# Decoder layer on one core: the first batch's self-attention moved into the weight set-up, its normalisations on ScalarE, grid values in bf16, and the down-projection added ahead of the gate product

**Profile.** The page is one execution under the profiler, slowest core; times in us unless marked ns, Lnnn a source line. Parts: engine busy times, 40 slices in busy tenths (PEclk is TensorE's granted clock), DMA queues, the critical chain, the costliest instruction groups (busy, mean ns, idle before and its releaser), DMA issues.

```text
span 1626.6 us, 31184 instructions
## 1 busy us (share of the span) xinstructions
PE 1372.0 (84%) x11267; PEld 792.3 (49%) x11344; DVE 1152.6 (71%) x2475; ACT 859.4 (53%) x2098; POOL 546.8 (34%) x494
## 2 busy tenths in 40 slices
PE   0223999889998899889998999889988899889987
PEld 0112665445544565445544564455544564455533
DVE  8995555885569656985679555985579556975577
ACT  2542564556635664556635564556635664556622
POOL 5883100660037201660047201660047201750055
PEclk9999999999999999999999999999999999999999
DMA  6321000000010000000010000000010000000001
GB/s 199 98 78 39 1 2 14 21 14 15 2 27 15 20 1 15 21 14 14 2 27 14 21 1 17 18 19 9 2 27 14 21 2 27 8 21 2 2 0 26
DMA packets 25285, 36.07 MB, mean 22 GB/s; under 512 B 2480, under 2 KB 10672, under 8 KB 25136
## 3 DMA queue, kind: packets, MB, share of 16 engines
q1 hardware_dynamic: 25136, 34.09, 7.8%
HBM read 25.69 MB, written 8.39 MB: 21 GB/s over the span
## 4 chain that ended last, share of the span: by engine, by line
PE 43%; DVE 32%; ACT 7%; issue 6%; POOL 3%; DMA 0%; SPq 0%; ACTq 0%; POOLq 0%; DVEq 0%
PE psum L1103 9%; PE psum L1120 9%; PE psum L529 8%; DVE top L812 6%; PE psum L1141 5%; DVE inter L838 4%; PE psum L1157 4%; DVE q L808 3%; PE psum L1106 3%; ACT p L957 3%; DVE nmx L762 2%; DVE top L815 2%; DVE stats L498 2%; DVE x_f L511 2%; DVE tmp L585 1%
## 5 line engine op out<-in xcount | busy, mean ns | idle before, releaser
L762 DVE TENSOR_REDUCE nmx<-psum 128x2 f32<-128x1024 f32 (+3 forms) x256 | 210.7, 823 | 167.0 <-PE psum L1106 166.3
L506 POOL TENSOR_TENSOR rstd<-var_eps,minus_half 128x1 f32<-128x1 f32 x96 | 58.2, 610 | 794.2 <-DVE var_eps L500 793.9
L957 ACT ACTIVATE p<-psum,nmx 128x384 f32<-128x384 f32 (+3 forms) x512 | 265.8, 527 | 64.0 <-DVE nmx L762 42.9
L775 DVE COPY pt<-psum 128x512 f32<-128x512 f32 (+3 forms) x256 | 124.7, 487 | 129.1 <-PE psum L1120 127.5
L1120 PE MATMUL psum<-ident,p 128*128 128x128 f32 x1280 | 204.8, 281 | 12.5 <-ACT pt L981 6.9
L1103 PE MATMUL psum<-k_f,q_f 32*128 32x512 f32 (+3 forms) x1024 | 206.9, 480 | 5.8 <-ACT p L957 5.3
L696 POOL TENSOR_TENSOR inter<-inter,rscale 128x512 f32<-128x512 f32 x128 | 140.1, 1095 | 143.7 <-DVE rscale L846 134.1
L1203 PE MATMUL psum<-wd_sb,iq_t 128*128 128x512 bf16 x483 | 135.3, 394 | 35.9 <-DVE x_res L855 29.3
L1120 PEld LDWEIGHTS psum<-ident,p 128*128 128x128 f32 x1280 | 138.6, 140 | 53.4 <-issue 19.0
L981 ACT COPY pt<-psum 128x512 f32<-128x512 f32 (+3 forms) x256 | 109.2, 426 | 97.8 <-PE psum L1120 95.5
L1181 PE MATMUL psum<-wg_sb,xq_t 128*128 128x512 bf16 x504 | 134.7, 391 | 20.3 <-DVE inter L838 20.3
(11 more groups left out here) (104 smaller groups left out, 2372.3 us busy)
## 6 DMA issues: line engine op xcount, KB each, us to landing
x_in<-in_x_dram SPq DMA_DIRECT2D x32, 256.0 KB, 4.0
out_dram<-x_res SPq DMA_DIRECT2D x64, 128.0 KB, 2.4
w_raw<-in_w_gate_dram SPq DMA_DIRECT2D x16, 256.0 KB, 2.8
w_raw<-in_w_up_dram SPq DMA_DIRECT2D x16, 256.0 KB, 3.1
w_raw<-in_w_down_dram SPq DMA_DIRECT2D x16, 256.0 KB, 3.9
ctx_in<-in_ctx_t_dram SPq DMA_DIRECT2D x8, 256.0 KB, 2.8
wq_raw<-in_wq_t_dram SPq DMA_DIRECT2D x1, 1024.0 KB, 8.4
wo_sb<-in_wo_t_dram SPq DMA_DIRECT2D x1, 1024.0 KB, 10.1
```

The source lines that it names most:

```text
L762: dve.tensor_reduce(nmx2[:, u % UNITS, 2 * pr:2 * pr + 2], where(("scores2", oc, qt, pr))[:, :, 0:(qt + 1) * P], AX_X, ALU.max, negate=Tru ...
L775: free(dve.tensor_copy(pt2[:, hh, 0:m], where(label)[:, 0, 0:m]), label)
L957: ins = act.activation(p2[:, (4 * u + hh) % P2_RING, 0:m], where(label)[:, hh % 2, 0:m], ACT.Exp, bias=nmx2[:, u % UNITS, hh:hh + 1], accu ...
```

**Old kernel.**

- median of 3 runs: 1630.95 us (1624.5 to 1632.29)
- the profiled execution: its time, its span: 1628.43 us, 1626.6 us
- TensorE matmul busy: 1372.0 us (84%)
- VectorE busy: 1152.6 us (71%)
- ScalarE busy: 859.4 us (53%)
- GpSimd busy: 546.8 us (34%)
- chain that ended last, share of the span: PE 43%, DVE 32%, ACT 7%, issue 6%, POOL 3%

**Reference program.**

```python
x = x + attn(layernorm(x))                       # 16 heads, segments of 128, every second row
x = x + xattn(layernorm(x), ctx, Wq, Wkv, Wout)  # 16 heads, causal
x = x + ffn(layernorm(x), w_gate, w_up, w_down)

def attn(x):                     # per segment and head: g = rows of the head's parity, 64 x 32
    p = softmax(g @ g.T / sqrt(32))
    ...                          # p @ g goes back to the rows that it came from, zeros elsewhere

def ffn(x, w_gate, w_up, w_down):
    inter = silu(q_act(x) @ q_w(w_gate).T) * (q_act(x) @ q_w(w_up).T)
    return q_act(inter) @ q_w(w_down).T

def q_w(w):                      # blocks of 32: a power of two as scale, 1 fraction bit, at most 6
    ...
```

**Modification.** The first batch's self-attention goes into the 16 set-up steps, one part of a tile in each step; both of its normalisations (before the self-attention and before the cross-attention) are done by ScalarE in three instructions. All its PSUM users take slot C1, and the turned weights have one bank where they had two. x, the context and the key and value weights are loaded after the first three steps' weights. The grid values are written in bf16 (w_grid) and clipped in place. The block scales are kept for 4 steps, not 16. In the feed-forward network take_down stands ahead of gated in its step. In the second block the first batch has only the last five steps left (head).

```diff
+SCALES = 4
...
+def first_step(j):
+
+    t, part = divmod(j, 4)
+    return ([("xT1", t)], [("scores1", t, 0), ("scores1", t, 1)], [("v", t)], [("out1", t)])[part]
...
-            plan[("T", "C1")[turn[0] % 2]].append(label)
+            plan[("T", "C1")[turn[0] % 2] if b else "C1"].append(label)
...
-            ("w_clip", [P, 2, 3, D], F32), ("w_q", [P, 2, 3, D], BF16),
...
+            ("w_sum", [P, 3, D], F32), ("w_grid", [P, 2, 3, D], BF16), ("w_q", [P, 2, 3, D], BF16),
...
-        def turned_of(n):
-            return psum[:, 6 + n % 2, 0:256].bitcast(BF16)
+        def turned_of():
+            return psum[:, 6, 0:256].bitcast(BF16)
...
+        def normalise_first(act, dst, t, p):
+
+            k = (p - 1) * T + t
+            act.wait_ge(S[f"rstd{p}_ready"], t + 1)
+            act.mul(less_mean[:, k:k + 1], moments[:, k, 0:1], -1.0).then_inc(S[f"less_mean{p}_ready"], 1)
+            act.wait_ge(S[f"less_mean{p}_ready"], t + 1)
+            act.activation(first_shift[:, k:k + 1], less_mean[:, k:k + 1], ACT.Identity,
+                           scale=rstd[:, k:k + 1]).then_inc(S[f"first_shift{p}_ready"], 1)
+            act.wait_ge(S[f"first_shift{p}_ready"], t + 1)
+            if p == 1 and t >= 2:
+                until_filled(act, ("out1", t - 2))
+            act.activation(dst, x_in[:, t, :], ACT.Identity, bias=first_shift[:, k:k + 1],
+                           scale=rstd[:, k:k + 1]).then_inc(S[f"xn{p}_ready"], 1)
...
             def _(sp):
-                for a in range(2):
-                    load_x(sp, 0, a)
+                for j in range(RAW):
+                    load_weights(sp, j)
+                load_x(sp, 0, 0)
                 sp.dma_start(ctx_in[:], ctx_t[0]).then_inc(ctx_loaded, 16)
+                sp.dma_start(wkv_raw[:], wkv_t).then_inc(wkv_loaded, 16)
+                load_x(sp, 0, 1)
...
             def _(pool):
...
+                attend_pool(pool, 0, 0)
+                for j in range(STEPS):
+                    scaled_back(j)
+                    if j + 2 < STEPS:
+                        scaled_rows(j + 2)
+                    if j >= 2:
+                        attend_pool(pool, 0, j - 1)
+                attend_pool(pool, 0, 4 * T - 1)
+                attend_pool(pool, 0, 4 * T)
...
             def _(dve):
...
+                    sum_done = count(dve.scalar_tensor_tensor(out=total, in0=magic, scalar=W_ROUND, in1=y,
+                                                              op0=ALU.add, op1=ALU.add))
+                    if j == 0:
+                        attend_vector(dve, link, 0, 0)
...
+                    if j >= 2:
+
+                        dve.wait_ge(wq_ready, j - 1)
+                    rounded_done = count(dve.scalar_tensor_tensor(out=grid, in0=magic, scalar=W_ROUND, in1=total,
+                                                                  op0=ALU.add, op1=ALU.subtract, reverse1=True))
...
+                    dve.wait_ge(w_chain, rounded_done)
+                    dve.tensor_scalar(grid, grid, W_MAX, -W_MAX, ALU.min, ALU.max).then_inc(wclip_ready, 1)
+                    if j + 1 < STEPS:
+                        exponents(j + 1)
+                    if later:
+                        inverse(j + 2, top_done)
+                    if j == 1:
+                        low_ctx(dve, 0)
+                    if j == 2:
+                        dve.wait_ge(w_high, 1)
+                        dve.tensor_tensor(wkv_hl[:, 1], wkv_raw[:], wkv_hl[:, 0].bitcast(F32),
+                                          ALU.subtract).then_inc(wkv_ready, 1)
+                    if j >= 3:
+                        attend_vector(dve, link, 0, j - 1)
+
+                attend_vector(dve, link, 0, 4 * T - 1)
+                dve.wait_ge(w_high, 2)
+                dve.tensor_tensor(wq_hl[:, 1], wq_raw[:], wq_hl[:, 0].bitcast(F32), ALU.subtract).then_inc(consts_done, 1)
+                attend_vector(dve, link, 0, 4 * T)
...
             def _(pe):
                 for j in range(STEPS):
+                    for label in first_step(j):
+                        if label == ("v", 0):
+                            pe.wait_ge(wkv_ready, 1)
+                        attend_product(pe, label)
                     pe.wait_ge(wq_ready, j + 1)
                     for m in range(3):
-                        if 3 * j + m >= 2:
-                            pe.wait_ge(w_stored, 3 * j + m - 1)
+                        if 3 * j + m:
+                            pe.wait_ge(w_stored, 3 * j + m)
...
             def _(act):
...
+                    if j == 0:
+                        high_ctx(act, 0)
+                        normalise_first(act, xn1[:, 0, :], 0, 1)
+                    if j % 4 == 0:
+                        take_xt1(act, j // 4)
+                    if j % 4 == 1:
+                        exps1(act, j // 4)
+                    if j % 4 == 2:
+                        take_v(act, j // 4)
+                    if j % 4 == 3 and j > 4:
+                        normalise_first(act, xn[:, j // 4 - 1, :], j // 4 - 1, 2)
...
+                    if j % 4 == 3 and j // 4 + 1 < T:
+                        normalise_first(act, xn1[:, (j // 4 + 1) % 2, :], j // 4 + 1, 1)
...
+                normalise_first(act, xn[:, T - 1, :], T - 1, 2)
...
                     for i in range(P1_STEPS):
+                        if i % 4 == 3 and i > 4:
+                            take_down(b * T + i // 4 - 1)
                         if i < CHUNKS:
                             gated(b * CHUNKS + i)
-                        if i % 4 == 3 and i > 4:
-                            take_down(b * T + i // 4 - 1)
```

More of the change, by code:

```diff
@@ new lines, in until_values, with part_of, by_head, chain @@
+        def until_values(eng, u):
+            oc, qt = units[u]
+            if qt == LAST_QT:
+                until_filled(eng, ("outT", oc))
+            else:
+                eng.wait_ge(S["values_done"], (T - 1) * oc + place[qt] + 1)
+        P1_STEPS = 4 * T + 5
+        dve_links = [0]
+        STATS_AT = {2: 2, 6: 3}
+        def part_of(i):
+            return divmod(i - 1, 4)
+        def by_head(ap):
+            return ap.rearrange("p (h d) -> p h d", h=H)
+        def chain(eng, signal, n):
+            def link(ins):
+                n[0] += 1
+                ins.then_inc(signal, 1)
+                eng.wait_ge(signal, n[0])
+            return link
@@ new lines, in three, with load_x @@
+        def three(pe, dst, pairs, stop=True):
+            terms = [(w[i], x[j]) for i, j in ((0, 0), (0, 1), (1, 0)) for w, x in pairs]
+            for n, (w, x) in enumerate(terms):
+                last = pe.matmul(dst, w, x, start=(n == 0), stop=(stop and n == len(terms) - 1))
+            return last
+        def load_x(sp, b, a):
+            for e in range(2):
+                sp.dma_start(x_in[e * HALF:(e + 1) * HALF, 2 * a:2 * a + 2, :],
+                             x_dram[b, e, :, 2 * a:2 * a + 2, :]).then_inc(x_loaded[a], 16)
@@ new lines, in attend_pool @@
+        def attend_pool(pool, b, i):
+            t, part = part_of(i)
+            g = b * T + t
+            if part == 2 and 0 <= t < T:
+                until_freed(pool, ("out1", g))
+                pool.tensor_tensor(x_in[:, t, :], tmp1[:, t % 2, :], x_in[:, t, :],
+                                   ALU.add).then_inc(S["x1_ready"], 1)
+            if i == 0:
+                power(pool, 1, b * T)
+            if part == 1 and 0 <= t < T - 1:
+                power(pool, 1, g + 1)
+            if part == 3 and 0 <= t < T:
+                power(pool, 2, g)
@@ new lines, in low_ctx, with attend_vector @@
+        def low_ctx(dve, b):
+            dve.wait_ge(S["ctx_high"], b + 1)
+            dve.tensor_tensor(ctx_hl[:, 1, :], ctx_in[:], ctx_hl[:, 0, :].bitcast(F32),
+                              ALU.subtract).then_inc(S["ctx_ready"], 1)
+        def attend_vector(dve, link, b, i):
+            t, part = part_of(i)
+            g = b * T + t
+            if i == 0:
+                dve.wait_ge(x_loaded[0], 32 * (b + 1))
+                moments_of(dve, link, x_in[:, 0, :], 1, b * T)
+                if b:
+                    low_ctx(dve, b)
+            if i == 1 and b:
+                dve.wait_ge(S["rstd1_ready"], b * T + 1)
+                normalise(dve, xn1[:, 0, :], x_in[:, 0, :], 1, b * T).then_inc(S["xn1_ready"], 1)
+            if part == 1 and 0 <= t < T - 1:
+                dve.wait_ge(x_loaded[(t + 1) // 2], 32 * (b + 1))
+                moments_of(dve, link, x_in[:, t + 1, :], 1, g + 1)
+            if part == 2 and 0 <= t < T - 1 and b:
+                dve.wait_ge(S["rstd1_ready"], g + 2)
+                normalise(dve, xn1[:, (t + 1) % 2, :], x_in[:, t + 1, :], 1, g + 1).then_inc(S["xn1_ready"], 1)
+            if part == 2 and 0 <= t < T:
+                for r in range(2):
+                    until_freed(dve, ("scores1", g, r))
+                link(dve.tensor_reduce(sum1[:, t % 2, :], e1[:, t % 2].rearrange("p r (c k) -> p c r k", k=HALF),
```

(108 more changed lines are left out.)

237 lines of the change are left out of this document (59 added, 178 removed).

**Predicted.** VectorE was taken to pace the set-up: 40 - 16 + 8 - 3, about 29 us less, 27 taken because of the loads; the reordered addition gives 11 more. Forecast 1593 us, range 1572 to 1611.

**After the run.** Run time went down by 1.7%.

| | before | changed |
|---|---|---|
| median | 1629.25 us (4 runs) | 1600.1 us (1598.43 to 1602.48, 4 runs) |
| span of the profiled execution | 1626.6 us | 1600.6 us |
| start of the first score product | 188.47 us | 167.25 us |

The kernel became faster: the ratio of the times is 0.9828, with a 95% interval of 0.9809 to 0.9847, which is 25 to 31 us. In the two profiled executions 21.2 us of the 26.0 lie ahead of the first score product and 4.8 us behind it.

What follows compares the result with a forecast made beforehand.

Steps and rivals of the forecast that it cites:

- The stage taken away: First batch's self-attention stage after the set-up: 40 of its 49 us go, some 8.5 us stay.
- VectorE sets the set-up's pace: Set-up loop of 16 steps, 7.29 us each: VectorE has no idle time to hide the added work.
- The single bank for the turned weights: Strongest counter-case: it and attention's waits stretch each set-up step by 3 us; with starved gate product, 1642 us; slower 0.03.
- The clip in bf16: VectorE's clip in the set-up loop shrinks from 0.96 us to about half, 8 us over 16 steps.
- The cost of the set-up: What the set-up gives back: 16 us of VectorE work, less 8 for the clip, plus 3 tail and 2 loads.
- VectorE's attention work: Statistics and row sums with scaling added to VectorE's set-up: some 4 us a tile, 16 us in all.
- a tail: Last tile's statistics and normalisation, after the set-up's last clip, add some 3 us.
- the loads: Loads of x now stand ahead of the fourth step's weights, so 27 us is taken instead of 29.
- The reordered addition: Feed-forward: adding ahead of the gate product frees the down-projection's bank about 2 us earlier, winning 11 of 29 us.
- the 80% that the prediction took: VectorE's assumed busy share in the feed-forward part, where the gate product would come 0.6 us later.

**Why the prediction was right, and where its sum was off.**

**The main cause.** The kernel before did the first batch's self-attention in a stage of its own, in which every engine waited in turn for the others: 48.9 us from the end of the weight set-up to the first score product of the cross-attention. The change does it inside the set-up, and that gap is 9.2 us. It bought these 39.7 us with a set-up that ends 18.5 us later, so 21.2 us are left, and the reordered addition in the feed-forward network (VectorE adds the down-projection to x ahead of the gate product) gives 5 to 8 us on top. With the set-up part alone the kernel took 1607.87 us, with the reordering alone 1621.57 us, against 1629.68 us of the kernel before beside them: 21.8 and 8.1 us, where both together gave 29.15 us. The prediction named this cause and this direction, and its time, 1593 us in a range of 1572 to 1611, was 7 us too low.

**The stage taken away, said to be 40 us: right.** The trace shows 39.7 us. What the prediction kept of the stage, 8.5 us for turning the normalised tiles and the first two projections, measures 9.2 us.

**VectorE sets the set-up's pace, so its added work is paid in full: right, but for the end.** Steps of the changed loop take 6.89 us without attention work, 7.89 us with a tile's statistics, 8.87 us with its row sum and scaling; one step took 7.29 us before. In the last steps VectorE waits for ScalarE, and one tile's statistics cost nothing there. Time that VectorE loses early is found again at the end: with the query and output weights loaded later the first score product came 4.3 to 5.1 us earlier. The single bank for the turned weights, feared to stretch every step by 3 us, held GpSimd up once, in the last step, by less than 0.1 us beyond the clip for which it waited anyway.

**The clip in bf16, said to save 8 us: right in kind, 6.4 us in size.** The 6.4 us are 16 times the fall of one clip. It fell from 0.96 to 0.56 us, not to half. With the f32 buffers put back alone the clip took 0.96 us again and the first score product came 6.3 us later in the profiles; the medians, 1605.51 and 1601.14 us, differ by 4.4 us. The Trainium skill, VectorE: DVE Perf Modes, section "Mode 4×_2P — both tricks at once", has this operation at four results a cycle with 16-bit operands; the trace shows the fall, and that part of the 0.96 us did not halve with the type.

**The cost of the set-up, said to be 13 us net: the step that failed, it is 18.5 us.** The sum was 16 us for VectorE's attention work, less 8 for the clip, 3 for a tail and 2 for the loads. One term was missing and one too small.
- The two subtractions that make the low parts of the context and of the key and value weights moved into the loop, and the sum had no term for them. They take 2.90 and 3.43 us there, on the engine that sets the pace; the first of them takes 0.68 us in the later batches. Each starts about 1.1 us into a scaling of 3.42 us on GpSimd and ends 0.55 and 1.08 us after it. Moved so that the first starts with 1.8 us of a shorter scaling left and the second with GpSimd idle, they took 2.36 and 1.21 us, and the time from the reading of the fourth step's weights to the first score product fell from 137.7 to 134.6 us; the kernel took 1596.41 us. The Trainium skill, SBUF — State Buffer, section "Who interferes with whom", says that a VectorE instruction with two SBUF inputs contends with a GpSimd instruction that reads SBUF, and under "SBUF: two separate sides" that whichever starts first holds the shared pair for the whole instruction; the trace agrees with it, by these end times.
- The loads of x, the context and the other weights stand ahead of the fourth step's weights. The sum took 2 us for that; VectorE waits 7.23 us there (6.82 us in a second profile), where the kernel before did not wait, and the fourth step starts 5.05 us later. With 2 MB of these loads, the query and output weights, put behind, the wait was 2.35 us, and the kernel took 1597.93 us.

The rest of the 18.5 us is the attention work itself, about 11 us in the loop by the step times above, and 1.6 us of tail, less 5.6 us that the shorter clips give back from the fourth step on. The prediction had 16 us for the attention work and 3 us for the tail, so these were too dear by 6 us, and by luck this covered more than half of what the subtractions and the loads cost beyond the sum, 6.3 and 3 us. The tail also holds a third collision: GpSimd's last addition to x began 0.05 us after VectorE's subtraction for the query weights and took 3.37 us in place of 1.27, with the last tile's statistics waiting for it.

**The reordered addition, said to give 11 of 29.3 us: it gave 5 to 8.** TensorE waited 29.3 us for the addition that frees the down-projection's bank. With the reordering alone the time fell by 8.1 us (5 to 9 by the interval), 5.0 us of it measured behind the first score product in the traces. The wait did go to zero, but TensorE waited 31.4 us more elsewhere: for GpSimd's scaled values (25.4 to 40.8 us), for the gate product's bank (20.3 to 24.3 us), for the next batch's head (3.8 to 15.8 us). Between the gate products of chunks 3 and 15 of the first batch VectorE is busy for 94% of the time, 50.30 of 53.6 us, not the 80% that the prediction took, so an earlier addition is a later gate product. This stretch became 0.4 us longer, and only behind it, where VectorE has room, 1.1 us were won, 0.7 us in all.

What the prediction had nowhere is TensorE's clock. Behind the last gate product TensorE stands idle for about 2.1 us, and in the kernel before the clock then fell in each of the first seven batches (a mean granted clock of 0.90, once 0.80, over 17 us; where it was read in slices of 1 us, 0.50, that is 1.2 GHz, for about 3 us). With the reordering alone it stayed at 1.00, 2.4 GHz, in five of the seven. A batch took 180.9 to 181.2 us before where the clock fell only there, 181.06 us with the reordering where it fell there too, and 180.2 to 180.5 us where it stayed up. So in those batches the gain came with the clock and not with the wait that was taken away. It fits that TensorE's matmuls took 1362.0 us in place of 1372.0, while the waits told above grew by 2.1 us in sum.

**What stays open.** Why the clock falls less often with the new order is not shown: the idle time ahead of the fall is as long. Where it fell differs between executions too: in the profile with the f32 buffers, which has the new order, it stayed up in only two of seven batches, and 1436.1 us passed behind the first score product, where the other profiles with this order have 1433.0 to 1434.1 us and the two with the old order 1437.4 and 1438.1 us. Nor was it tried what the set-up's normalisations on ScalarE give by themselves, or the query weights' subtraction at another place in the tail.

**What to carry to other kernels.**

A stage in which the engines wait in turn for each other can be hidden in a loop that one engine paces, at the price of what that engine does for it: here 39.7 us were bought with 18.5. Before such a move, price every instruction that lands on the pacing engine, small ones too, at what it takes next to the other engines' work, and look at what the moved loads now stand in front of. A long wait, 29.3 us here, is worth little when the engine it waits for is busy throughout: look for the stretch where that one has room. And compare the granted clock batch by batch before a gain is put down to a wait.

**What the runs showed of the hardware.**

- The same subtraction on VectorE, 128 x 512 f32 from two SBUF operands, took 0.68 us, or 2.36 and 2.90 us when GpSimd was inside a scaling of 128 x 1536 as it started. The other way round, GpSimd's addition of 128 x 512, 1.27 us in the median, took 3.37 us when VectorE had begun a subtraction of 128 x 2048 just before it.
- VectorE's wait for the fourth step's weights, in profiles with the same order of loads, was 7.23, 6.82, 6.68, 5.14 and 1.75 us. Where it was 1.75 us VectorE came later: the weights were read at 26.52 us, and at 26.75 us with the wait of 5.14 us.
- The changed kernel took between 1598.43 and 1603.82 us in nine runs; with 2 MB of its loads later, between 1597.24 and 1598.26 us in four.
- In the 17 us behind a batch's last gate product, with TensorE idle for about 2.1 us, the granted clock was 0.80 or 0.90 in all fourteen batches of the two profiles with the old order, and 1.00 in ten of the fourteen of the profiles with the reordering alone and with both parts.
